# Graph-attention and mixture-of-experts block on one core: zero matmuls ahead of the first rows, the first bias asked for first, two relus moved to VectorE, raw weights signalled by kind

### Which function is being tuned?

```python
# block 1: two graph-attention layers on ctx, the adjacency is layernorm(x)
def gat_layer(x, adj, W, a_self, a_neigh, b):
    feat = einsum('nf,hfo->hno', x, W)
    e = leaky_relu(a_self.feat[:, :, None] + a_neigh.feat[:, None, :]) + -1e10 * (1 - adj)
    out = softmax(e) @ feat + b
    return elu(concat_heads(out))
x = x + gat_layer(gat_layer(ctx, layernorm(x), W0, ...), layernorm(x), W1, ...)
# block 2: 64 experts, top 6 of each token, up to 128 tokens per expert and half of the batch
#          axis folded into tokens, plus a shared expert
x = x + moe(layernorm(x), gate_w, gate_up, down, sh_gate, sh_up, sh_down)
```

### What was edited?

The edits, all near the start of the program: TensorE multiplies a tile of zeros, which VectorE sets, three times ahead of the first transposes and once behind them; the load of b0t stands ahead of the load of W0 in ScalarE's queue; for batch 0 the relu of chunks 1 and 3 runs on VectorE, as one tensor_scalar; the single semaphore of the raw weights becomes three.

```diff
+            blank = at("blank", [P, 2 * P])
...
+        gate_in, up_in, down_in, blank_ready = (sem(s) for s in ("gate_in", "up_in", "down_in", "blank_ready"))
...
-                sp.dma_start(gate_raw[:], a["gate_w"]).then_inc(raw_in, 16)
+                sp.dma_start(gate_raw[:], a["gate_w"]).then_inc(gate_in, 16)
...   (both shared-up loads signal up_in, the shared-down load signals down_in)
                 def weight_turn(j):
                     if j == 0:
-                        pe.wait_ge(raw_in, 64)
+                        pe.wait_ge(gate_in, 16)
+                    elif j == KC:
+                        pe.wait_ge(up_in, 32)
+                    elif j == 3 * KC:
+                        pe.wait_ge(down_in, 16)
...   (first_layer on TensorE)
                     if m >= 2:
                         pe.wait_ge(l1_exp, m - 1)
+                    if m in (3, 5):
+                        pe.wait_ge(h1_ready, m - 1)
...
+                def keep_busy(n):
+                    for _ in range(n):
+                        nc.tensor.matmul(bank[7][:, 0:2 * P], blank[:, 0:P], blank[:], start=True, stop=True)
+                pe.wait_ge(blank_ready, 1)
+                keep_busy(3)
                 pe.wait_ge(consts, 1)
                 nodes_turn(0)
+                keep_busy(1)
                 pe.wait_ge(w0_in, 16)
...   (first_layer on ScalarE)
-                    nc.scalar.activation(ex1[:, c % 2, :], L1[c % 2][:], ACT.Exp, bias=b0t[:, c:c + 1])
-                    nc.scalar.activation(h1T[:, b % 2, c, :], L1[c % 2][:], ACT.Relu,
-                                         bias=b0t[:, c:c + 1]).then_inc(l1_exp, 1)
+                    last = nc.scalar.activation(ex1[:, c % 2, :], L1[c % 2][:], ACT.Exp, bias=b0t[:, c:c + 1])
+                    if b or c % 2 == 0:
+                        last = nc.scalar.activation(h1T[:, b % 2, c, :], L1[c % 2][:], ACT.Relu, bias=b0t[:, c:c + 1])
+                    last.then_inc(l1_exp, 1)
...   (ScalarE's queue: b0t, then w0, then b1bc)
+                act.dma_start(b0t[:], ...).then_inc(b0_in, 16)
                 act.dma_start(w0[:]..., a["W0"]...).then_inc(w0_in, 16)
-                act.dma_start(b0t[:], ...).then_inc(b0_in, 16)
...   (first_layer on VectorE)
                     dve.wait_ge(l1_exp, m + 1)
+                    if b == 0 and c % 2:
+                        link(nc.vector.tensor_scalar(h1T[:, b % 2, c, :], L1[c % 2][:], b0t[:, c:c + 1], 0.0, ALU.add, ALU.max))
                     nc.vector.scalar_tensor_tensor(...).then_inc(h1_ready, 1)
...
+                nc.vector.memset(blank[:], 0.0).then_inc(blank_ready, 1)
+                dve.wait_ge(b0_in, 16)
                 for c in range(KC):
                     first_layer(0, c)
```

More of the change, by code:

```diff
@@ L211, in main_block @@
         x_in = [sem(f"x_in{b}") for b in range(B)]
-        w0_in, b0_in, small_in, w1_in, b1_in, raw_in = (sem(s) for s in ("w0_in", "b0_in", "small_in", "w1_in", "b1_in", "raw_in"))
+        w0_in, b0_in, small_in, w1_in, b1_in = (sem(s) for s in ("w0_in", "b0_in", "small_in", "w1_in", "b1_in"))
+        gate_in, up_in, down_in, blank_ready = (sem(s) for s in ("gate_in", "up_in", "down_in", "blank_ready"))
         consts, vch, pch = sem("consts"), sem("vch"), sem("pch")
@@ L384, in _ @@
                 load_x(1)
-                sp.dma_start(gate_raw[:], a["gate_w"]).then_inc(raw_in, 16)
-                sp.dma_start(raw[:, 0:SC, :], a["sh_gate"].rearrange("(s p) d -> p s d", p=P)).then_inc(raw_in, 16)
-                sp.dma_start(raw[:, SC:2 * SC, :], a["sh_up"].rearrange("(s p) d -> p s d", p=P)).then_inc(raw_in, 16)
+                sp.dma_start(gate_raw[:], a["gate_w"]).then_inc(gate_in, 16)
+                sp.dma_start(raw[:, 0:SC, :], a["sh_gate"].rearrange("(s p) d -> p s d", p=P)).then_inc(up_in, 16)
+                sp.dma_start(raw[:, SC:2 * SC, :], a["sh_up"].rearrange("(s p) d -> p s d", p=P)).then_inc(up_in, 16)
                 load_nodes(3)
                 load_x(2)
-                sp.dma_start(raw_down[:], a["sh_down"].rearrange("(c p) s -> p c s", p=P)).then_inc(raw_in, 16)
+                sp.dma_start(raw_down[:], a["sh_down"].rearrange("(c p) s -> p c s", p=P)).then_inc(down_in, 16)
                 load_x(3)
@@ L993, in silu @@
                     nc.scalar.activation(sg[:, m % 2, :], UP[0][:], ACT.Silu).then_inc(sg_ready, 1)
+                act.dma_start(b0t[:], a["b0"].rearrange("h o -> (h o)").rearrange("(p c) -> p c", c=KC)).then_inc(b0_in, 16)
                 act.dma_start(w0[:].rearrange("f (h o) -> f h o", h=H),
                               a["W0"].rearrange("h f o -> f h o")).then_inc(w0_in, 16)
-                act.dma_start(b0t[:], a["b0"].rearrange("h o -> (h o)").rearrange("(p c) -> p c", c=KC)).then_inc(b0_in, 16)
                 act.dma_start(b1bc[:], a["b1"].rearrange("h o -> (h o)").rearrange("(u d) -> u d", u=1)
```

### What did one profiled run look like?

How to read it: one execution, slowest core, us unless ns; L and a number is a source line. 1 busy time by engine, 2 the same in 40 slices (tenths; PEclk the granted TensorE clock), 3 DMA queues, 4 the chain that set the end, 5 groups by cost and what they waited for, 6 DMA issues and landing times.

```text
span 552.4 us, 8212 instructions
## 1 busy us (share of the span) xinstructions
PE 529.5 (96%) x3015; PEld 353.2 (64%) x3015; DVE 259.1 (47%) x681; ACT 167.5 (30%) x344; POOL 226.0 (41%) x221
## 2 busy tenths in 40 slices
PE   6899999899999999999999999999999999999975
PEld 3445544445466877877778777787777777864422
DVE  1876779999912333332323232233332332335751
ACT  4766697775121211211212121211121121200000
POOL 4052154664070544544445354444545544442000
PEclk9999999999999999999999999999999999999989
DMA  8956377779374999999999999999999999938972
GB/s 290 374 202 231 105 255 236 297 235 413 116 205 146 301 346 350 317 326 344 292 347 308 309 365 308 344 301 342 324 320 350 330 310 360 202 43 232 386 291 80
DMA packets 53996, 155.15 MB, mean 281 GB/s; under 512 B 7296, under 2 KB 8832, under 8 KB 52416
## 3 DMA queue, kind: packets, MB, share of 16 engines
q1 hardware_dynamic: 34192, 109.47, 53.2%
q0 software_dynamic: 16320, 40.39, 30.8%
q10 hardware_dynamic: 3440, 4.72, 2.4%
HBM read 116.28 MB, written 38.28 MB: 280 GB/s over the span
## 4 chain that ended last, share of the span: by engine, by line
PE 62%; DMA 14%; DVE 13%; issue 5%; SPq 2%; ACT 2%; POOL 1%; POOLq 0%; DVEq 0%; ACTq 0%
PE bank L864 27%; DMA out<-y,table 7%; PE bank L751 5%; PE bank L884 5%; PE bank L853 5%; PE bank L733 5%; PE bank L881 4%; PE bank L874 4%; PE bank L639 4%; DMA raw_down<-in_sh_down 3%; DMA gu_w<-out 2%; DVE x L1151 2%; DVE bn L1154 2%; DVE ones_hi L1216 2%; DMA odd_sum<-y,table 1%
## 5 line engine op out<-in xcount | busy, mean ns | idle before, releaser
L864 PE MATMUL bank<-gxT,gu_w 128*128 128x128 f32 x1536 | 182.0, 275 | 0.0
L864 PEld LDWEIGHTS bank<-gxT,gu_w 128*128 128x128 f32 x1536 | 176.6, 192 | 0.5 <-issue 0.5
L1374 DVE TENSOR_TENSOR hidT<-bank,eg 64x128 f32<-64x128 f32 x192 | 55.7, 290 | 184.6 <-ACT eg L1092 182.9
L562 POOL DMA_INDIRECT out<-y,table x33 | 52.2, 1581 | 151.8 <-DVE y L1383 138.7
L733 PE MATMUL bank<-xnT,upT 128*128 128x512 f32 x192 | 88.6, 599 | 2.6 <-DVE shid L1256 1.8
L1082 ACT ACTIVATE gxT<-bank 128x512 f32<-128x512 f32 x64 | 38.2, 597 | 131.5 <-PE bank L853 131.5
L568 POOL DMA_INDIRECT gx<-rows_dram,table x64 | 63.1, 986 | 27.2 <-issue 18.6
L1092 ACT ACTIVATE eg<-bank 128x256 f32<-128x256 f32 x64 | 24.6, 384 | 134.3 <-PE bank L864 134.3
L1383 DVE TENSOR_SCALAR y<-bank,gx 128x512 f32<-128x512 f32 x64 | 45.1, 746 | 30.7 <-PE bank L884 30.7
L733 PEld LDWEIGHTS bank<-xnT,upT 128*128 128x128 f32 x192 | 34.1, 190 | 39.2 <-issue 32.7
L639 PE MATMUL bank<-w,h1T 128*128 128x512 f32 x128 | 57.7, 593 | 0.0
(11 more groups left out here) (176 smaller groups left out, 456.1 us busy)
## 6 DMA issues: line engine op xcount, KB each, us to landing
gu_w<-in_gate_up SPq DMA_DIRECT2D x64, 768.0 KB, 7.8
dn_w<-in_down SPq DMA_DIRECT2D x32, 768.0 KB, 7.9
x<-in_x SPq DMA_DIRECT2D x4, 1024.0 KB, 14.3
feat_dram<-feat SPq DMA_DIRECT2D x16, 256.0 KB, 3.4
out<-shid SPq DMA_DIRECT2D x8, 512.0 KB, 3.8
odd_sum<-shid SPq DMA_DIRECT2D x8, 512.0 KB, 4.4
rows_dram<-rows ACTq DMA_DIRECT2D x4, 1024.0 KB, 9.4
gu_w<-out SPq DMA_DIRECT2D x4, 1024.0 KB, 9.5
```

The lines of the kernel that those rows point to most:

```text
L562: pool.indirect_dma_start(sums[lane(e)], bass.IndirectOffsetOnAxis(ap=table[:, e:e + 1], axis=0), y[:, e % YB, :], None, compute_op=ALU.ad ...
L864: last = nc.tensor.matmul(GU[e % 2][:, m * P:(m + 1) * P], gu_w[:, e % U, c, m * P:(m + 1) * P], gxT[:, e % 2, c, :], start=(c == 0), stop ...
L1374: last = nc.vector.tensor_tensor(hidT[h[1], q % 2, h[0], :], GU[v][u[1], u[0] * P:(u[0] + 1) * P], eg[g[1], g[0] * P:(g[0] + 1) * P], ALU. ...
```

### How long did it take before?

| what | value |
|---|---|
| median of three runs | 554.48 us |
| the profiled execution, its own time | 555.53 us |
| its span in the trace | 552.4 us |
| busy over the span: TensorE, VectorE, ScalarE | 529.5, 259.1, 167.5 us |
| 12.1 to 25.9 us: TensorE, VectorE, ScalarE busy | 13.80, 11.42, 10.10 of 13.80 us |
| 25.9 to 27.5 us: TensorE busy | 0.16 of 1.60 us |
| 27.5 to 56 us: TensorE, VectorE busy | 28.50, 20.23 of 28.50 us |
| 56 to 100 us: TensorE, VectorE busy | 43.12, 37.01 of 44.00 us |
| 100 to 150 us: TensorE, VectorE busy | 45.62, 48.42 of 50.00 us |
| 150 to 470 us: TensorE busy, DMA share | 319.90 of 320.00 us, 0.98 |
| 470 to 552 us: TensorE busy | 70.82 of 82.00 us |
| chain of waits over the span | TensorE 62%, DMA 14%, VectorE 13% |

### Faster or slower?

Run time went up by 1.4%.

The kernel became slower: 560.94 us (median of six runs) against 553.58 us for the kernel before (median of six), a ratio of 1.0143 with a 95% interval of 1.0113 to 1.0172. The profiled execution took 559.55 us, its span 557.6 us.

The account below looks back on a forecast made before the run. TensorE's program order was taken to set the pace up to 56 us, after a first-layer relay of TensorE, ScalarE and VectorE. The 1.4 us gap plus about 0.4 us at the start gave 554.5 - 1.8 = 552.7 us, between 550.0 and 555.2.

Parts of the forecast that it names:

- W0 slips by about the 0.59 us of its issue, from 5.60 to about 6.2: First layer's start: with the bias loaded first, W0 comes 0.59 us later, yet the exp begins about 0.7 us earlier.
- The sure gain is the gap of 1.4 us: TensorE's gap where the first gate weights wait for the shared-down load, last of four on one semaphore: all 1.4 us saved.
- Zeros ahead of it should give back about 1 us.: First layer: TensorE ran at half speed, about 1.06 us a pass; multiplying zeros beforehand should return about 1 us.
- Chunk 3 behind VectorE's relu and join of chunk 1.: First layer, batch 0: chunk 3 must wait for VectorE, until 10.7 us, and ends at 11.7; batch 1's turn at 12.1.
- it held the exp: First layer's start: the bias load was said to hold the first exp to 7.93 us in the kernel before.
- 0.4 instead of 1.7: Second layer's start: about 0.4 us earlier rather than 1.7, because chunk 3 waits behind VectorE.
- The rest hands it on.: After the start: table, experts and tail all start from it and pass the gain on; VectorE two thirds full to 56 us.
- The forecast sum of 1.8 us: Whole kernel: the 1.4 us gap and the second layer's start about 0.4 us earlier, taken off 554.5 us.
- The rival named: Bias and W0 land no sooner, VectorE's relay costs 1 us, the gap's gain is swallowed: about 555.5 us; no separate chance.
- swallow the gap's gain: Part of the rival: VectorE, 97% full from 100 to 150 us, absorbs the gain from the removed gap.

### Why was the prediction wrong?

The prediction was 552.7 us, between 550.0 and 555.2, a gain of 1.8 us; measured were 560.94 us against 553.58, 1.43% slower (1.13 to 1.72%). It gave slower by over 1% a chance of 0.03.

**The step that failed: "W0 slips by about the 0.59 us of its issue, from 5.60 to about 6.2".** TensorE's first product slipped to 16.10 us, by 10.5 us. The prediction took the time from issue to landing as fixed, so that a load asked for half a microsecond later lands half a microsecond later. But W0 (the first layer's weights) took 3.9 us to land before and 14.8 us after. The 5.60 was misread as well: W0 had landed at 4.7 us, and TensorE waited for the turned nodes, ready at 5.49, so by these numbers half a microsecond more would have cost nothing. This is the main cause of the outcome: with only the loads of W0 and of the bias b0t swapped in the kernel before, it took 561.11 us (1.0177 of before, 1.0118 to 1.0237), and with W0 put back in front in the changed kernel it took 549.76 us (0.9971, 0.9939 to 1.0004), with the second layer's start at 12.28 us instead of 23.78.

Why half a microsecond costs ten: W0 consists of about 1,024 packets of 256 bytes. Started ahead of the 1 MB load of W1 on the other queue, it sent 966 of them in one microsecond. After the swap both were asked for at 1.26 us and W1 started first; W0's packets then went nearly one for one with those of the other queue, first W1's of 1 KB (201 against 251 in a microsecond), then those of the x load, 55 against 56 that hold 7 KB on average. Asking for W1 one place later, with the bias still ahead of W0, brought W0 back to 5.8 us and the time to 552.11 us (1.0007 of before). Making W0 wait for W1's issue, with nothing ahead of it in its own queue, put it at 17.9 us and the time at 562.77 us (1.021). So it is W1's start ahead of W0, and not the bias's small packets, that takes W0's burst away.

**"The sure gain is the gap of 1.4 us".** The wait of the gate weights on the shared-down load went, but not as a gain of the three semaphores in this kernel: TensorE came to these weights 9.8 us later, at 37.2 us, when all four loads had landed, and with the swap alone and the old single semaphore the wait was gone as well. With W0 in front again the three semaphores removed it as forecast: the gate weights were turned at 25.68 us with no wait.

**"Zeros ahead of it should give back about 1 us."** The mechanism was right, its condition was not met. With W0 in time, taking the zeros out delayed the second layer from 12.28 to 13.52 us, 1.24 us. In the changed kernel TensorE stood idle for 10.9 us between the zeros and W0, the granted clock was 0.51 from 7.7 to 12.1 us, the lower of the two levels, and the first chunk again took 1.1 us a pass (two from 16.10 us to the exp at 18.30). The zeros bought nothing there. This agrees with the Trainium skill, "TensorE: Matmul & The Clock Gate", section "What's actually happening": the slow state is the default, and idling brings it back. The recorded clock does not show it in every run: in the kernel before it reads 1.00 from 3.7 to 12.1 us, over the passes of 1.06 us, so half speed rests there on the length of the passes alone.

**"Chunk 3 behind VectorE's relu and join of chunk 1."** This held: with W0 in time chunk 3 started at 10.78 us after a wait of 1.04 us on VectorE (forecast: join of chunk 1 done at 10.7) and the second layer at 12.28 (forecast: 12.1). The first exp came at 7.18 us (forecast: 7.2), with the bias second in the queue: it landed 5.3 us after its issue at 1.32, and ScalarE waited for TensorE, not for it. So the swap had little to win here. In the kernel before, where the bias took 6.6 us to land, ScalarE's exp began 2.33 us after TensorE's first product (5.60 to 7.93), against 2.20 us without zeros and with no wait for the bias (5.84 to 8.04): it held the exp by about 0.13 us, in one execution each.

The two relus on VectorE cost about 1 us by themselves: from the first product to the second layer it took 7.68 us with them, both in the change (16.10 to 23.78) and with W0 in front and no zeros (5.84 to 13.52), and 6.68 us with ScalarE's relus in the kernel before with the loads swapped (14.84 to 21.52). The forecast had allowed 1.3 us for them (0.4 instead of 1.7). With W0 in time the zeros made up for that, so that this part of the change was worth only 0.25 us (12.28 against 12.53); zeros without the moved relus were not run.

**"The rest hands it on."** It did, with the other sign: the table and the experts came 9.7 us later, up to the last of them (11.25 us at the second layer less the 1.4 us gap is 9.85). The medians differ by only 7.4 us: the tail (the last scatters and products) gave back about 2 us, and in the traces the last scatter landed only 8.1 us later. The forecast sum of 1.8 us stands beside a measured gain of 0.29% with W0 put back in front, some 1.6 us (by 0.9971), whose interval just includes no gain.

**The rival named**, that the bias and W0 land no sooner and the relay through VectorE costs the start 1 us, looked at the right loads, but the bias did land sooner (3.8 us instead of 7.9), W0 11.4 us later, and the end at 555.5 us was far too early. Nor did VectorE swallow the gap's gain: with W0 in front the table came at 149.4 instead of 151.3 us.

What stays open is how the start of a load is ordered among the queues: in the traces the load asked for first goes first, and the next begins to send about 0.9 us later behind W0 (in the kernel before) and about 2.8 us later behind W1 (where W0 was made to wait for W1's issue). Neither what sets these times nor what decides when two loads are asked for at the same time is shown.

### What carries over to other kernels?

The order of two loads in one queue is a decision about every other queue: before moving a load of many small packets, look in the queues' packet counts whether it goes out in a burst, and what starts beside it. Here a load with packets of 256 bytes that had to be early was early only when it was asked for ahead of the 1 MB loads of the other queue, and half a microsecond was enough. And a gain counted further down the program (a gap, a clock) holds only while the first data still land in time.

### What did the runs show of the hardware that was not expected?

Two queues that share the DMA engines sent equal numbers of packets, not of bytes: 66 to 66 in a microsecond with 0.02 MB against 0.38 MB. A load of 256-byte packets that started first sent 966 of them in a microsecond while the other queue sent 61, and with W0 asked for 0.46 us ahead of x the same was seen (920 against 32). The tiny load of the bias, 2 KB, took 3.0 us from issue to landing as the first of its queue, 5.3 and 6.6 us behind an early W0, and 16.6 us behind a late one.
